# Order of the up projection's low-rank product and high-part copy, and of the first chunk's side work, in a gated cross-attention block

### What is the reference?

```python
x = x + tanh(g_xattn) * attention(layernorm(x), ctx, mask)   # 16 heads of 16, 64 keys, softmax, bias, Wo
x = x + tanh(g_ffn) * ffn(layernorm(x))
# ffn: h = qat(x, W_fc, b_fc, A_fc, B_fc); h = gelu(h); h = qat(h, W_proj, b_proj, A_proj, B_proj)   256 -> 1024 -> 256
def fake_quant_weight(w):                    # int8, one scale for the whole matrix
    scale = max(abs(w)) / 127
    return clip(round(w / scale), -128, 127) * scale
def qat(x, W, b, A, B):                      # A, B of rank 16
    return x @ fake_quant_weight(W).T + b + 2.0 * (x @ A.T) @ B.T
```

### What was edited?

Three things change in the steady loop. The low-rank product of an up tile stands directly behind that tile's low product (in the last chunk the products of tiles 0 and 1 stand behind the low product of tile 2). The high copy of a tile stands directly behind its GELU. In the first chunk the two reads of the transposed W_proj stand behind the copies of tiles 2 and 4, and its transposes one tile later.

In the first chunk: the mask is loaded ahead of the first half of W_fc; the gating of bo stands behind the first query copies; the gating of b_proj and the spread of A later; the W_fc maximum is spread before the first weighted values and its scale worked out ahead of the first normalisation; the split of B_proj is parted from that of B_fc and stands, with its transposes, much later; the queries of chunk 1 stand behind the transposes of the feed-forward input and behind the first low-rank product.

```diff
@@ -40,7 +40,7 @@
              (("first_q", 1), 7), (("kT", 1), 4)]
     order += scores(0, 0) + [(("q", 0, 1), 5), ("v", 4)] + scores(0, 1) + [("aT", 7)] + shifts(0, range(8))
     order += [(("wmaxT", 0), 4)] + values(0, 0) + values(0, 1)
-    order += [(("wfcT", 0), 5), (("wfcT", 1), 6), ("bprojT", 4), (("wmaxT", 1), 5)]
+    order += [(("wfcT", 0), 5), (("wfcT", 1), 6), (("wmaxT", 1), 5)]
     for c in range(chunks):
         if c:
             order += shifts(c, range(8)) + values(c, 0) + values(c, 1)
@@ -57,6 +57,8 @@
             if c == 0:
                 order += [(("wprojT", n), n) for n in range(2)]
             order += scores(c + 1, 1)
+            if c == 0:
+                order += [("bprojT", 3)]
     return order + [(("down", chunks - 1, t), t) for t in range(4)]
 
 
@@ -232,8 +234,8 @@
             sp.dma_start(wk_sb[:], Wk.rearrange("(k p) n -> p k n", p=P)).then_inc(k_loaded, 16)
             sp.dma_start(wq_sb[:], Wq.rearrange("(k p) n -> p k n", p=P)).then_inc(q_loaded, 16)
             wfc_rows = W_fc.rearrange("(n f p) d -> n p f d", n=2, p=P)
+            sp.dma_start(mask_neg[:], mask.rearrange("a c (t p) k -> p (a c t) k", p=P)).then_inc(mask_loaded, 16)
             sp.dma_start(wfc_halves[0], wfc_rows[0]).then_inc(wfc_loaded[0], 16)
-            sp.dma_start(mask_neg[:], mask.rearrange("a c (t p) k -> p (a c t) k", p=P)).then_inc(mask_loaded, 16)
             sp.dma_start(bo_gated[:], bo.partition_broadcast(P)).then_inc(bo_loaded, 16)
             sp.dma_start(wfc_halves[1], wfc_rows[1]).then_inc(wfc_loaded[1], 16)
             sp.dma_start(wv_sb[:], Wv.rearrange("(k p) n -> p k n", p=P)).then_inc(v_loaded, 16)
@@ -294,20 +296,23 @@
                 pool.wait_ge(rstd_ready[0], c + 2)
                 nc.gpsimd.tensor_tensor(mean_off[:], minus_mean[:], rstd[:, 0], ALU.mult).then_inc(mean_off_ready, 1)
 
-            def lora_parts():
+            def bfc_split():
                 pool.wait_ge(lora_b_loaded, 32)
-                bproj_copies = bproj_lora[:].unsqueeze(2).unsqueeze(2).broadcast_to([P, KD, 2, 2, R])
-                bfc_copies = bfc_lora[:].unsqueeze(2).broadcast_to([P, FC, 4, R])
+                copies = bfc_lora[:].unsqueeze(2).broadcast_to([P, FC, 4, R])
+                nc.gpsimd.tensor_scalar(bfc_parts[:, :, :, 0], copies, 1.0, 0.0, ALU.mult, ALU.add).then_inc(parts_high, 1)
+                pool.wait_ge(parts_high, 1)
+                nc.gpsimd.tensor_tensor(bfc_parts[:, :, :, 1], copies, bfc_parts[:, :, :, 0].bitcast(F32),
+                                        ALU.subtract).then_inc(parts_ready, 1)
+
+            def bproj_split():
+                copies = bproj_lora[:].unsqueeze(2).unsqueeze(2).broadcast_to([P, KD, 2, 2, R])
                 for g in range(2):
-                    nc.gpsimd.tensor_scalar(bproj_parts[:, :, g, 0], bproj_copies[:, :, 0], 1.0, 0.0, ALU.mult, ALU.add)
-                nc.gpsimd.tensor_scalar(bfc_parts[:, :, :, 0], bfc_copies, 1.0, 0.0, ALU.mult, ALU.add)\
-                    .then_inc(parts_high, 1)
-                pool.wait_ge(parts_high, 1)
+                    nc.gpsimd.tensor_scalar(bproj_parts[:, :, g, 0], copies[:, :, 0], 1.0, 0.0, ALU.mult, ALU.add)\
+                        .then_inc(parts_high, 1)
+                pool.wait_ge(parts_high, 3)
                 for g in range(2):
-                    nc.gpsimd.tensor_tensor(bproj_parts[:, :, g, 1], bproj_copies[:, :, 0],
-                                            bproj_parts[:, :, g, 0].bitcast(F32), ALU.subtract)
-                nc.gpsimd.tensor_tensor(bfc_parts[:, :, :, 1], bfc_copies, bfc_parts[:, :, :, 0].bitcast(F32),
-                                        ALU.subtract).then_inc(parts_ready, 1)
+                    nc.gpsimd.tensor_tensor(bproj_parts[:, :, g, 1], copies[:, :, 0],
+                                            bproj_parts[:, :, g, 0].bitcast(F32), ALU.subtract).then_inc(parts_ready, 1)
 
             def shift(c, u):
                 pool.wait_ge(max_ready, nth(c, UNITS, u))
@@ -344,7 +349,7 @@
                 round_weights(0, half, wfc_halves[half], wfc_rounded, wfc_clipped)
             inverse_deviation(0, slice(0, T), 3)
             mean_offsets(1)
-            lora_parts()
+            bfc_split()
 
             for c in range(CHUNKS):
                 if c == 1:
@@ -358,6 +363,7 @@
                 if c == 0:
                     for half in range(2):
                         round_weights(1, half, wproj_halves[half], wproj_rounded, wproj_clipped)
+                    bproj_split()
                     pool.wait_ge(rows_gated, 2)
                 pool.wait_ge(normed_ready[1], nth(c, T, T - 1))
                 add_rows(c, bproj_gated, x2_b_ready)
@@ -515,10 +521,10 @@
             act.wait_ge(gates_loaded, 32)
             nc.scalar.activation(gates_tanh[:], gates[:], ACT.Tanh).then_inc(gates_ready, 1)
             first_normed_transposed(1)
-            gate_row(bo_gated, 0)
             first_queries_out(0)
             first_queries_out(1)
             act.preload_act_table_set(EXP_AND_LN)
+            gate_row(bo_gated, 0)
             queries_out(0, 1)
 
             def attention_first():
@@ -527,30 +533,30 @@
                 place_values()
                 exponentials(0, 2)
                 exponentials(0, 3)
-                spread_a()
                 exponentials(0, 4)
                 exponentials(0, 5)
                 guess_inverse(0, 0)
                 exponentials(0, 6)
                 exponentials(0, 7)
-                gate_row(bproj_gated, 1)
+                spread_a()
+                unround_wfc(0)
                 guess_inverse(0, 1)
-                unround_wfc(0)
                 unround_wfc(1)
                 read_wfcT(0)
                 read_wfcT(1)
-                wait_full(act, "bprojT")
-                nc.scalar.activation(bprojT[:], bank("bprojT")[0:LR, 0:D], ACT.Copy).then_inc(freed("bprojT"), 1)
                 normalise_input(1, range(T))
+                gate_row(bproj_gated, 1)
                 normed_transposed(1)
                 read_bfcT(0)
                 read_bfcT(1)
-                queries_out(1, 0)
 
             def attention_start(c):
                 exponentials(c, 0)
                 exponentials(c, 1)
                 exponentials(c, 2)
+                if c == 1:
+                    wait_full(act, "bprojT")
+                    nc.scalar.activation(bprojT[:], bank("bprojT")[0:LR, 0:D], ACT.Copy).then_inc(freed("bprojT"), 1)
                 copy_t2(c - 1, 0)
                 exponentials(c, 3)
                 exponentials(c, 4)
@@ -592,7 +598,9 @@
                     key = ("x2T", c, k)
                     wait_full(act, key)
                     nc.scalar.activation(x2T_hi[:, k], bank(key), ACT.Copy).then_inc(x2hi_ready, 1)
-                if c < LAST:
+                if c == 0:
+                    queries_out(1, 0)
+                elif c < LAST:
                     queries_out(c + 1, 1)
                 key = ("lora1", c)
                 wait_full(act, key)
@@ -601,15 +609,14 @@
                 nc.scalar.activation(t1[:], bank(key)[0:LR], ACT.Copy, scale=lora_gain[:, 0:1]).then_inc(t1hi_ready, 1)
                 if c == 0:
                     act.preload_act_table(ACT.Gelu)
+                    queries_out(1, 1)
                     unround_wproj(0)
                     unround_wproj(1)
-                gelu(c, 0)
-                for f in range(1, FC):
+                for f in range(FC):
                     gelu(c, f)
-                    hidden_high(c, f - 1)
-                    if c == 0 and f in (1, 2):
-                        read_wprojT(f - 1)
-                hidden_high(c, FC - 1)
+                    hidden_high(c, f)
+                    if c == 0 and f in (2, 4):
+                        read_wprojT(f // 2 - 1)
                 if c < LAST:
                     act.preload_act_table_set(EXP_AND_LN)
             copy_t2(LAST, 0)
@@ -778,11 +785,11 @@
                     for u in range(m * PAIRS, (m + 1) * PAIRS):
                         row_maxima(0, u)
                 largest_wfc(1)
-                normalise(0, 0)
                 weight_scale(0)
                 dve.wait_ge(x_loaded[1], 16)
                 layernorm_stats(0, 1, range(T))
                 layernorm_moments(0, range(T), 3)
+                normalise(0, 0)
                 low_a()
                 normalise(0, 1)
                 largest_wproj()
@@ -993,7 +1000,7 @@
                 done(last, "aT")
 
             def transpose_bproj():
-                pe.wait_ge(parts_ready, 1)
+                pe.wait_ge(parts_ready, 3)
                 dst = claim("bprojT")
                 for k in range(KD):
                     last = nc.tensor.transpose(dst[0:LR, k * P:(k + 1) * P],
@@ -1146,20 +1153,26 @@
                 for f in range(EARLY):
                     up_high(c, f)
                 lora1(c)
+                if c == 0:
+                    queries(1, 1)
                 if c < LAST:
```

(26 more changed lines are left out.)

### Where does the old version spend its time?

One profiled execution on the slowest core, in us unless ns is written; L12 is line 12 of the kernel. 1 busy time (PEld: TensorE's weight loads), 2 busy tenths in 40 slices (PEclk: granted clock), 3 DMA queues, 4 the chain that ended last, 5 costly groups with the idle time before them and its releaser, 6 DMA issues.

```text
span 258.5 us, 3384 instructions
## 1 busy us (share of the span) xinstructions
PE 200.7 (78%) x1238; PEld 146.8 (57%) x1238; DVE 131.8 (51%) x280; ACT 122.1 (47%) x219; POOL 82.0 (32%) x110
## 2 busy tenths in 40 slices
PE   7698827598466898998738989995569898746794
PEld 4575416356443884966516839773249477533693
DVE  3688773415311928665334768563248269221234
ACT  3335664339413667463236765533346733322442
POOL 4468292760311091370311503721313205100000
PEclk9999986689755599999777999999757999965599
DMA  5990000001300000000000000000000010000002
GB/s 159 318 301 1 3 1 1 0 1 56 108 0 0 0 3 20 20 23 20 0 0 1 3 20 23 20 22 3 0 0 0 0 43 22 20 0 0 3 0 81
DMA packets 10026, 8.38 MB, mean 32 GB/s; under 512 B 3181, under 2 KB 9738, under 8 KB 10010
## 3 DMA queue, kind: packets, MB, share of 16 engines
q1 hardware_dynamic: 9554, 8.03, 9.9%
q10 hardware_dynamic: 456, 0.14, 0.4%
HBM read 6.07 MB, written 2.10 MB: 32 GB/s over the span
## 4 chain that ended last, share of the span: by engine, by line
PE 62%; ACT 13%; DVE 10%; POOL 5%; issue 5%; DMA 3%; SPq 1%; DVEq 0%; ACTq 0%
PE ps L1099 13%; PE ps L1079 10%; PE ps L1083 7%; PE ps L897 5%; DVE h_lo L736 5%; ACT ps L507 5%; PE ps L1027 5%; PE ps L1053 4%; ACT h_hi L512 3%; PE ps L1090 3%; DMA bo_gated<-in_L_xattn_bo 3%; PE ps L1016 3%; PE ps L1036 3%; PE ps L888 2%; POOL rstd L286 2%
## 5 line engine op out<-in xcount | busy, mean ns | idle before, releaser
L315 POOL TENSOR_TENSOR shifted<-shifted,row_max 128x512 f32<-128x512 f32 x32 | 32.7, 1043 | 80.9 <-DVE row_max L696 80.9
L736 DVE TENSOR_TENSOR h_lo<-ps,h_hi 128x512 fp32r<-128x512 f32 x32 | 21.9, 688 | 63.0 <-ACT h_hi L512 63.0
L507 ACT ACTIVATE ps<-ps,bias_cols,wscale 128x512 f32<-128x512 f32 x32 | 24.1, 752 | 57.5 <-PE ps L1090 57.5
L1079 PE MATMUL ps<-x2T_hi,wfcT 128*128 128x512 f32 x64 | 27.0, 518 | 28.6 <-DVE h_lo L736 26.3
L1099 PE MATMUL ps<-wprojT,h_hi 128*128 128x288 f32 x128 | 40.3, 335 | 3.9 <-DVE h_lo L736 3.9
L1099 PE MATMUL ps<-wprojT,h_lo 128*128 128x288 f32 x128 | 37.8, 316 | 0.0
L1079 PEld LDWEIGHTS ps<-x2T_hi,wfcT 128*128 128x128 f32 x64 | 12.4, 226 | 39.2 <-DVE h_lo L736 34.0
L1099 PEld LDWEIGHTS ps<-wprojT,h_hi 128*128 128x128 f32 x128 | 26.9, 210 | 6.3 <-DVE h_lo L736 3.9
L1099 PEld LDWEIGHTS ps<-wprojT,h_lo 128*128 128x128 f32 x128 | 26.8, 209 | 0.2
L428 ACT ACTIVATE probsT<-ps 128x512 f32<-128x512 f32 x32 | 18.7, 596 | 16.0 <-PE ps L1027 15.9
L1083 PE MATMUL ps<-x2T_lo,wfcT 128*128 128x512 f32 x64 | 24.6, 483 | 0.0
(11 more groups left out here) (144 smaller groups left out, 326.0 us busy)
## 6 DMA issues: line engine op xcount, KB each, us to landing
wfc_sb<-in_L_ffn_W_fc SPq DMA_DIRECT2D x2, 512.0 KB, 7.5
wproj_sb<-in_L_ffn_W_proj SPq DMA_DIRECT2D x1, 1024.0 KB, 8.4
wproj_sb<-in_x SPq DMA_DIRECT2D x2, 512.0 KB, 4.3
out<-x_front SPq DMA_DIRECT2D x8, 128.0 KB, 1.7
out<-wproj_sb SPq DMA_DIRECT2D x8, 128.0 KB, 1.7
x_front<-in_x SPq DMA_DIRECT2D x2, 256.0 KB, 3.6
x_front<-in_x SPq DMA_DIRECT2D x1, 512.0 KB, 6.7
wk_sb<-in_L_xattn_Wk SPq DMA_DIRECT2D x1, 256.0 KB, 3.9
```

Of the source, the lines that this page charges most:

```text
L315: nc.gpsimd.tensor_tensor(scores, scores, row_max[:, u].unsqueeze(2).broadcast_to([P, HH, KC]), ALU.subtract)\
L507: nc.scalar.activation(bank(key), bank(key), ACT.Gelu, bias=bfc_cols[:, f:f + 1], scale=wscale[:, 0:1])\
L736: nc.vector.tensor_tensor(h_lo[:, f], bank(key), h_hi[:, f].bitcast(F32), ALU.subtract)\
L1079: nc.tensor.matmul(dst, wfcT[:, k, f * P:(f + 1) * P], x2T_hi[:, k], start=(k == 0), stop=False)
```

### How long did it take before?

| quantity | value |
|---|---|
| time, median of 3 | 257.99 us (256.37 to 258.52) |
| profiled execution, its own time / span | 260.22 us / 258.5 us |
| PE (TensorE matmul) busy | 200.7 us, 78% |
| DVE (VectorE) busy | 131.8 us, 51% |
| ACT (ScalarE) busy | 122.1 us, 47% |
| POOL (GpSimd) busy | 82.0 us, 32% |
| mean granted TensorE clock | 0.848 of full speed |
| chain that ended last, shares | PE 62%, ACT 13%, DVE 10%, POOL 5%, issue 5%, DMA 3% |
| DVE row maxima (L696), masked scores (L690) | 677 ns, 683 ns each, x32 |
| high product (L1079), low product (L1083) | 518 ns, 483 ns a matmul, x64 each |

### What did the forecast say?

It took a round trip through four banks in the up projection, with a falling clock, to bound the kernel: 258 - 48 (four stages) - 4 (first chunk) + 4 (clock) = 210 us; it predicted 209 us, range 202 to 220 us.

### What happened to the run time?

Faster: a run takes 22.0% less time than it did.

The kernel after took 201.66 us (median of four, 200.42 to 201.8) against 258.25 us before, a ratio of 0.7805 with a 95% interval of 0.775 to 0.7859.

What follows compares the result with a forecast made beforehand.

Steps and rivals of the forecast that it cites:

- round trip: Up projection: TensorE waits 2.08 us on VectorE's low part in a trip through four banks; removing both detours saves 48 us.
- VectorE's fifth low part: Up stage: five low parts end near 128.2, so the down projection starts 12 us earlier than 140.13.
- five matmuls a tile: TensorE's need per up tile: 2.5 us by the table's means, which mix both clocks, estimated 1.2 us at full clock.
- the clock term: Whole kernel: 4 us given back for stretches in which the granted clock still falls.
- 4 us together: First chunk's moves: B_proj's part perhaps 2 us, queries perhaps 2.5 us, later bo gating under 1 us, taken as 4 us.
- The forecast's way to lose: Next chunk's scores: early half clock, then later queries and B_proj transposes stall them, about 262 us; chance of slower 0.02.

### Why was the prediction wrong on the size?

**The mechanism was right.** The forecast was that the up projection waits for a round trip: its eight tiles go round four PSUM banks, and TensorE can write tile f+4 only when ScalarE and VectorE have read tile f. Two detours lengthened that trip, a low-rank product issued two tiles late and a high copy issued one tile late. The forecast was that both go and that each of four stages ends 12 us earlier. The three stages without weight work went from 24.8, 24.7 and 25.1 us to 12.8, 12.8 and 12.6 us. This is the main cause of the measured outcome: the new loop alone, with the first chunk as before, took 205.1 us against 258.4 us, and TensorE's wait of 2.08 us for a freed bank is gone.

The 12 us a stage are in part a lucky hit. The forecast ended the stage with VectorE's fifth low part, at 1.4 us a tile. In the kernel after the tiles follow each other at 1.27 us, and in chunk 1 the fifth low part is done 1.1 us before the first down matmul. What ends the stage is TensorE's own queue, the scores of the next chunk among it, which the forecast's five matmuls a tile left out.

**The step that failed is the clock term.** The forecast took the four stages as 48 us and then said: "give back 4 us for stretches in which the clock still falls", so 44 us for the loop. The new loop alone gave 53.3 us. The 48 us were right: in that run's trace the four stages are 48.7 us shorter together. The clock did not take 4 us away. The three attention stretches between the up stages, with nearly the same work in the same order, became 5.7 us shorter. Of these, two had a granted clock of 0.90 and 0.92 before and 1.00 with the new loop, and they gave 2.9 and 1.8 us; the third had 1.00 both times and gave 1.0 us. The first of them, in the kernel before and with the new loop alone (window, length, busy PE, PEld, DVE, ACT, POOL, granted clock, DMA):

```profile
85.28:115.35 30.07, 29.11 (x177) 22.94 (x178) 20.37 (x48) 18.16 (x36) 13.81 (x17) 0.90 0.04 14
```

```profile
70.79:97.95 27.16, 26.20 (x177) 19.89 (x177) 19.41 (x46) 17.85 (x35) 13.80 (x17) 1.00 0.04 15
```

The first 16 down matmuls took 4.2 us in chunks 0 and 2 before and 2.1 us after. The two profiled executions lie 3.7 us further apart than the medians, so the parts outside the stages (2.2 us ahead of the first stage, 5.7 us, 0.4 us in the tail) are sizes of single executions.

Inside a stage the clock's share was part of the 12 us already. Chunk 1's up stage in the kernel after and in the kernel before, same columns:

```profile
95.10:107.90 12.80, 12.80 (x110) 10.02 (x110) 10.64 (x18) 9.51 (x16) 5.57 (x6) 1.00 0.04 12
```

```profile
115.30:140.10 24.80, 17.03 (x109) 11.72 (x107) 9.63 (x17) 9.16 (x15) 5.61 (x6) 0.79 0.02 6
```

So 17.0 us of busy TensorE became 12.8 us for the same work, by the clock, and 7.8 us of idle time went. That the low clock was a cost of its own was shown by a run with the old order and matmuls of zeros in the waits: 246.1 us against 258.0 us, 12 us faster for added work. The Trainium skill has the case in "TensorE: Matmul & The Clock Gate", section "A second HAM failure mode: psum-queue depth-cycling": an engine that idles briefly between groups while it cycles through the banks has its clock go up and down. The traces agree for the waits of the kernel before: 0.79 over the stage with waits of 2.08 us, 1.00 without them. With the high copy alone moved, waits of 1.03 us were left in that stage, and the clock stayed at 1.00.

**The first chunk was undersized too.** The forecast had "4 us together" for the moves there. They gave 6.5 us with the old loop (251.9 against 258.4 us) and 7.7 us with the new one (197.4 against 205.1 us, both with early reads of W_proj). Undone one at a time in the kernel after, the parts cost 3.0 us (B_proj's split, forecast as 2), 2.9 us (the W_fc scale and the steps that go with it, to which the forecast gave nothing), 1.4 us (mask and bo, forecast as under 1) and 0.9 us (chunk 1's queries, forecast as 2.5). Only the first of these is clear of the noise of the runs. The forecast's own parts add up to more than the 4 us that it took.

**A loss was missed.** The change also put ScalarE's reads of the transposed W_proj later, the second behind the copy of tile 4. Until it is read, the transposed W_proj holds banks 0 and 1, which chunk 1's scores need. TensorE waited 3.65 us there, after which the clock fell again. With the transposes at their old places and the reads behind the copies of tiles 1 and 2 the kernel took 197.4 us and not 201.7 us: 4.3 us that the forecast didn't see.

**The sum.** 53.3 us from the loop and 7.7 us from the first chunk, less 4.3 us for the late reads, make 56.7 us, against 56.6 us measured and 48 us in the forecast's sum. The clock term accounts for 9.3 us of what was missing, and the other two errors, 3.7 us too little and 4.3 us too much, nearly cancel. The forecast's sum is 210 us, and it named 209 us. With the clock term at nothing the sum would have been 206 us; the range's low end, 202 us, lay 4 us below that, and a clock that pays used up all of it.

**What each half of the loop is worth.** The low-rank product directly behind its tile gave 50.5 us alone (207.9 us), the high copy directly behind its GELU 38.3 us alone (220.0 us), both 53.3 us. Both shorten one loop of waits. Before, one tile went through for each trip, 3.5 us with the clock held up by matmuls of zeros; with both halves moved it is one tile for 1.27 us, and TensorE no longer waits.

**The slower side.** The forecast's way to lose was that late queries and B_proj transposes would stall the next chunk's scores at a half clock. The scores were stalled and ran at a half clock, 3.65 us of waiting in chunk 0, but by the W_proj reads, and it happened once.

### What carries over to other kernels?

When tiles go round a few banks, write the trip of one tile down (last matmul, each reader in its queue's order, the claim that waits) and count how many tiles are served by one trip; here, moving one instruction ahead by one place in ScalarE's queue was worth 38 us by itself. If recurring waits of two microseconds in TensorE's timeline go with a granted clock below 1, price their removal twice: the wait itself, and every matmul behind it that ran at half speed, in the next stage too. And look at each bank that moved work holds on to: an early or late reader of one buffer may close the bank of something unrelated.

### What did the runs show of the hardware?

- Added matmuls made the kernel faster. With 31 matmuls of zeros in each up stage the granted clock was 1.00 in the stages of chunks 1 to 3, where it had been 0.79, 0.81 and 0.67, and 0.94 in that of chunk 0, where it had been 0.69. The time went from 258.0 to 246.1 us.
- Waits that recur in each tile were not alike. Waits of 2.08 us went with a clock of 0.79 over a stage; waits of 1.03 us, in the run with the high copy alone moved, with 1.00.
- Arriving earlier at a wait can come out slower. In the run that moved chunk 1's first scores behind other products, TensorE idled 2.35 us ahead of the second scores and not 1.24 us. The same 32 matmuls took 2.09 us in place of 1.17 us, the clock stayed low for the products behind them (1.22 us against 0.74 us for two), and the kernel took 195.4 us in place of 193.5 us, though the intervals of the two overlap a little. The length of the wait alone does not tell: with the new loop alone and with the high copy alone the same scores stood behind 2.35 and 2.54 us of idling and took 1.17 us.
- Moving one small result, the spread maximum of W_proj, to another bank was worth 3.9 us (197.4 to 193.5 us), although the transposes that it let go ahead take 1.0 us. In the runs with the 3.86 us hole ahead of them the products behind it had a mean granted clock of 0.68 to 0.72, and 1.00 in the run without it. That the hole brought the clock down is not shown by itself.
